# Cross-attention block: the four transposes of a finished head are put ahead of the step's scores in every attention step

**Trace summary.** How to read it: one execution, slowest core, us unless ns; L and a number is a source line. 1 busy time by engine, 2 the same in 40 slices (tenths; PEclk the granted TensorE clock), 3 DMA queues, 4 the chain that set the end, 5 groups by cost and what they waited for, 6 DMA issues and landing times.

```text
span 1128.3 us, 16213 instructions
## 1 busy us (share of the span) xinstructions
PE 1106.7 (98%) x5516; PEld 897.7 (80%) x5516; DVE 540.4 (48%) x1016; ACT 411.4 (36%) x1405; POOL 199.8 (18%) x192
## 2 busy tenths in 40 slices
PE   6999999999999999999999999999999999999998
PEld 5777777787777777888888888888888888888887
DVE  6986877878878674444114214124114124114222
ACT  3258887877878882321111111111111111111110
POOL 6325445455455330000000000000000000000000
PEclk8999999999999999999999999999999999999999
DMA  7443232331431433233002002002002001101000
GB/s 219 156 138 107 76 120 93 97 120 58 123 129 47 155 113 112 94 131 113 1 1 112 0 0 112 0 0 106 5 0 77 34 0 74 37 0 46 28 0 37
DMA packets 49541, 80.98 MB, mean 72 GB/s; under 512 B 21035, under 2 KB 21035, under 8 KB 47467
## 3 DMA queue, kind: packets, MB, share of 16 engines
q1 hardware_dynamic: 49515, 80.65, 21.7%
HBM read 49.57 MB, written 22.68 MB: 64 GB/s over the span
## 4 chain that ended last, share of the span: by engine, by line
PE 88%; DVE 6%; ACT 3%; issue 1%; DMA 0%; POOL 0%; SPq 0%; DVEq 0%; ACTq 0%; POOLq 0%
PE bank L415 26%; PE bank L417 25%; PE bank L416 25%; PE bank L541 5%; PE bank L561 4%; PE bank L579 2%; ACT probs L755 2%; PE bank L426 2%; DVE x_tok L800 1%; DVE neg_max L905 1%; DVE q_pair L816 1%; ACT q_pair L706 1%; DVE q_pair L813 1%; DVE q_pair L821 0%; DMA probs_t<-in_ctx 0%
## 5 line engine op out<-in xcount | busy, mean ns | idle before, releaser
L725 ACT ACTIVATE h_f<-bank,vec 128x512 f32<-128x512 f32 x128 | 88.2, 690 | 581.7 <-PE bank L417 581.7
L883 DVE CAST h_hi<-h_f 128x512 fp32r<-128x512 f32 x128 | 54.6, 426 | 473.2 <-ACT h_f L725 471.2
L755 ACT ACTIVATE probs<-bank,neg_max 128x120 f32<-128x120 f32 x512 | 177.8, 363 | 63.8 <-DVE neg_max L905 61.6
L415 PE MATMUL bank<-x_hi,w_hi 128*128 128x512 f32 x512 | 199.7, 390 | 0.0
L416 PE MATMUL bank<-x_hi,w_lo 128*128 128x512 f32 x512 | 199.2, 389 | 0.0
L417 PE MATMUL bank<-x_lo,w_hi 128*128 128x512 f32 x512 | 199.2, 389 | 0.0
L415 PE MATMUL bank<-h_hi,w_hi 128*128 128x512 f32 x512 | 199.2, 389 | 0.0
L416 PE MATMUL bank<-h_hi,w_lo 128*128 128x512 f32 x512 | 199.2, 389 | 0.0
L417 PE MATMUL bank<-h_lo,w_hi 128*128 128x512 f32 x512 | 199.2, 389 | 0.0
L396 POOL TENSOR_TENSOR probs<-probs,row_inv 128x480 f32<-128x480 f32 x128 | 127.1, 993 | 201.5 <-DVE row_inv L890 201.3
L905 DVE TENSOR_REDUCE neg_max<-bank 128x4 f32<-128x480 f32 x128 | 83.6, 653 | 63.2 <-PE bank L541 61.4
(11 more groups left out here) (100 smaller groups left out, 1306.5 us busy)
## 6 DMA issues: line engine op xcount, KB each, us to landing
x_tok<-in_x SPq DMA_DIRECT2D x8, 1024.0 KB, 5.8
xT_now<-in_xT SPq DMA_DIRECT2D x8, 1024.0 KB, 4.8
x_scratch<-x_out SPq DMA_DIRECT2D x32, 256.0 KB, 2.1
x_in<-x_scratch SPq DMA_DIRECT2D x8, 1024.0 KB, 5.3
w_raw<-in_w SPq DMA_DIRECT2D x32, 256.0 KB, 2.9
x_res<-x_in SPq DMA_DIRECT2D x8, 1024.0 KB, 4.6
out_y<-w_raw SPq DMA_DIRECT2D x32, 256.0 KB, 2.1
k_pair<-k_scratch SPq DMA_DIRECT2D x128, 60.0 KB, 2.0
```

The costliest lines, as they stand in the source:

```text
L415: pe.matmul(out, hi, moving_hi, start=start, stop=False)
L725: act.activation(h_f[:, m % 2, :], hidden_bank(b, m)[:, :], ACT.Silu, bias=vec[:, V_B1 + m:V_B1 + m + 1]).then_inc(silu_done, 1)
L755: e = act.activation(probs[:, g % 2, t, h * NK:(h + 1) * NK], s_bank[s % 2][:, h * NK:(h + 1) * NK], ACT.Exp, bias=neg_max[:, g % 2, c:c + ...
L883: dve.tensor_copy(h_hi[:, m % 2, :], h_f[:, m % 2, :]).then_inc(hhi_done, 1)
```

**Starting point.**

| what | value |
|---|---|
| median of 3 runs | 1132.93 us (1130.96 to 1133.43) |
| profiled execution, span | 1128.3 us |
| TensorE matmul busy | 1106.7 us, 98% |
| TensorE weight load busy | 897.7 us, 80% |
| VectorE / ScalarE / GpSimd busy | 540.4 / 411.4 / 199.8 us |
| TensorE in 182 to 224 us (attention) | 41.56 of 42.00 us busy, granted clock 1.00 |
| VectorE, ScalarE, GpSimd in the same 42 us | 34.06, 34.10, 21.69 us busy |
| TensorE in 436 to 1128 us (feed-forward) | 688.89 of 692.00 us busy |
| chain that ended last, by engine | PE 88%, DVE 6%, ACT 3%, issue 1% |

**Task.**

```
q  = layernorm(q_x, ln_q_g, ln_q_b) @ Wq.T
kv = layernorm(kv_x, ln_kv_g, ln_kv_b) @ Wkv.T        # k and v, split into 16 heads of 32
attn = softmax(einsum('bhqd,bhkd->bhqk', q, k) * HD**-0.5)
out = einsum('bhqk,bhkd->bhqd', attn, v)              # back to [8, 512, 512]
x = q_x + out @ Wo.T + bo
h = silu(x @ W1.T + b1)
return x + h @ W2.T + b2
```

**Change tried.** TensorE's two parts at the head of a step, scores and transposes of a finished head, change places in steps 1 to 15 of every batch. Step 0 already had the transposes first. The instructions, their operands and their waits are the same, and the programs of the other engines are untouched.

```diff
-                    for part in (transposes_of_head, scores) if s == 0 else (scores, transposes_of_head):
+                    for part in (transposes_of_head, scores):
                         if tail and part == transposes_of_head:
                             times_v(s)
                         part(s)
```

**Estimate beforehand.** TensorE was taken to bound the attention, through work and waits for slackless chains its own scores start. Terms of 1.2 to 1.6 us a batch, 8 to 11 over seven batches, gave 1142 us, range 1136 to 1146.5 (8 in 10).

**After the run.** The kernel now needs 1.6% more time.

The kernel became slower: 1149.03 us, median of 4 runs (1148.3 to 1151.01), against 1132.12 us before on the same chip; the ratio is 1.0155 (95% interval 1.0143 to 1.0167). The spans of the two profiled executions are 1128.3 and 1146.3 us, 18.0 apart; the second belongs to the execution timed at 1148.3 us.

The account below looks back on a forecast made before the run.

Parts of the forecast that it names:

- the four terms: Four places paying in each attention batch: the boundary, step 1, step 6, steps 8 to 13; together 1.2 to 1.6 us.
- TensorE waits for chains that its own scores start, and they have no slack: Attention: once or more a batch TensorE waits for a chain one of its scores started; later scores lengthen the batch.
- Step 15 and the scores of step 0: Batch boundary: later scores in step 15 delay VectorE's low half of the next queries, which releases step 0's scores; 0.38 us.
- Step 6 and the normalized input: Step 6's scores start VectorE's chain to the normalized input, for which transposes already wait; 0.38 us a batch.
- Step 1 and the output projection of step 5: Step 1's transposes, put first, wait 0.44 us for the division; later scores reach step 5's output projection; about 0.4 us.
- the list of places that pay: The prediction's four paying places in a batch: the boundary, step 1, step 6, and between steps 8 and 13.
- Steps 8 to 13: Transposes wait for divisions again and GpSimd's low halves come later; 0.4 us a batch, some 0.1 to 0.3 given back.
- Something is given back where transposes follow transposes: Between steps 8 and 13, some 0.1 to 0.3 us a batch returns as transposes then follow transposes.
- The other side: Chains have slack, transposes fill scores' wait for exponentials: about 0.3 us a batch back, 1131 us; over 0.2% faster, chance 0.06.

Follow-up runs that it names:

- the short division: The kernel after the change, with GpSimd dividing only the first of four heads per tile: 1138.39 us against 1132.42 for the kernel before, ratio 1.0057.

**Why the direction was right and the size too small.**

The main cause of the 16.9 us (1132.12 to 1149.03 us) is that the scores of five steps in each batch, 3, 6, 10, 11 and 15, start later by one set of transposes, 0.36 to 0.44 us from start to start. Each is the first link of a chain over VectorE, ScalarE or GpSimd that TensorE already waited for at its other end, or nearly so. With the transposes first in these five steps alone (and in step 0, as before) the kernel took 1146.38 us against 1132.42, 14.0 us more. With them first everywhere but in these five it took 1136.73 against 1131.25, so leaving the five out of the full change saves 11.4 us. A second, smaller cause is that transposes put first wait for GpSimd's division: with the order changed in steps 1, 5, 9 and 13 alone the kernel took 1137.12 us against 1132.42.

The predicted time was 1142 us, with 1136 to 1146.5 as its range, which the measured 1149.03 us left at the top. The mechanism and three of the four terms held. The chain that starts in step 3 was left out, and those of steps 10 and 11 went into one guess that was too small.

For the terms, a batch is cut at five starts of TensorE where it waits for another engine: the query projection of step 13, the scores of step 0, the output projection of step 5, the first transposes of the input (end of step 7) and the next query projection of step 13.

- **TensorE waits for chains that its own scores start, and they have no slack: right.** The distance from the scores of step 3 to the output projection that they hold up was 5.60 us before and 5.68 after: the same chain, started later. In six steps in which nothing that binds hangs on the scores (2, 4, 7, 8, 12, 14) the new order cost nothing clear of noise: 1132.27 us against 1132.42.
- **Step 15 and the scores of step 0, put at 0.38 us a batch: right.** The stretch from the query projection of step 13 to the scores of step 0 grew from 8.03 to 8.39 us. The profile named ScalarE's exponentials as the releaser; the prediction read the queries instead, since the exponentials that were needed were done. With the order changed in the six harmless steps the profile names those queries for the same wait of 0.2 us, and the last exponential ends after the scores have started.
- **Step 6 and the normalized input, put at 0.38 us: right.** The stretch from the output projection to the first transposes of the input grew from 6.94 to 7.32 us. TensorE's idle time before the transposes went from 0.22 to 0.56 us.
- **Step 1 and the output projection of step 5, put at 0.4 us: the term was right, but another is missing beside it; the stretch grew by 0.83.** The term held the wait of step 1's transposes for GpSimd's division. With the order changed in steps 1, 5, 9 and 13 alone the stretch from the scores of step 0 to the output projection grew by 0.46 us. The step that failed is the list of places that pay: the scores of step 3 weren't on it, so their later start was put at nothing. They start a chain (row maxima, exponentials, VectorE's inverse sums, maxima of step 4 and the low half of the next queries) that ends at the output projection of step 5. With the order changed in steps 3, 6, 10, 11 and 15 the stretch, which holds only step 3 of them, grew by 0.45 us with no wait for a division. The two nearly add up.
- **Steps 8 to 13, put at 0.4 us less 0.1 to 0.3 given back: too small, it was 0.93.** Waits for the division made 0.18 us of it (the order changed in 1, 5, 9 and 13 alone). With the order changed in step 11 alone the stretch grew by 0.42 us: the maxima of step 11 stand ahead of the inverse sums of step 10, and these release four instructions of GpSimd in a row, two divisions and two low halves, the last of which the query projection of step 13 needs; the profile shows 0.30 us idle there. Steps 10 and 11 together made 0.75, so step 10 some 0.33, a difference and not a run of its own: VectorE scales the next part of the input only after that step's row maxima, and the last transposes of the input then wait. The prediction had put all of this into one guess and not followed the scores of steps 10 and 11 one by one.
- **Something is given back where transposes follow transposes: not seen.** In step 8, from the transposes of the input through scores and transposes of the head to the second matmul of the output projection, it is 1.62 us before (218.89 to 220.51) and 1.61 after (226.43 to 228.04). The records of single groups change, but not their sum.

In sum the prediction had 1.2 to 1.6 us a batch, and the trace 2.50: the chain of step 3 (0.4) and the stretch from 8 to 13 (0.93, where 0.1 to 0.3 net was allowed) are the difference. The three sets of steps by themselves cost 1.96, 0.62 and 0.01 us a batch, 2.59 together, so hardly anything comes from their acting on each other. The other side, that the transposes would fill a wait for the exponentials and make the kernel faster, failed with its premise: the wait in step 0 was not for exponentials, and its order wasn't changed.

**What to carry to other kernels.**

When two parts of an engine's program change places, work out the cost of every place, not of the average step: the part that moves back delays everything that hangs on it by the length of the part now ahead of it, and this is paid once for each chain that ends in a wait. List the waits of the engine over one whole period, follow each back to the instruction of that engine that started it, and count all of them, also those whose wait is just short of showing (a start that sits right behind another engine's end). Changing the order in one set of steps at a time, with the period cut at the waits, tells which steps pay; here five of fifteen steps cost 14.0 us alone, of 16.9 in all, and six cost nothing clear of noise.

**What the runs showed of the hardware.**

VectorE and GpSimd slow each other down in one place. VectorE normalizes the input of a batch with four instructions (128 x 512, float32, SBUF to SBUF), each of 0.53 to 0.54 us. In the kernels before and after the first of the four starts while GpSimd's division of 0.99 us is running and takes up to 0.857 us; the four take 2.22 to 2.23 us in each of six batches. With a division of 0.39 us that ends before the first starts, they take 1.90 to 1.91, and none of the 24 took over 0.543 us. In the first batch GpSimd is slowed too: in the kernel after, VectorE starts its first at 83.33 us and GpSimd its division at 83.49; the division took 1.20 us instead of 0.99, and one of the four normalizing instructions 1.208. The normalization lies on a path that TensorE waits for: with the short division the stretch from the output projection of step 5 to the first transposes of the input fell from 7.32 to 6.99 us, the same 0.33 us.

The Trainium skill, in "SBUF — State Buffer", SBUF: two separate sides, describes a pair of ports that GpSimd shares with VectorE instructions in a 2-port mode or with two SBUF inputs; whoever starts first holds it for its whole instruction while the other is blocked. The rows bear that out in kind, and in the first batch for both engines; no run shows in which mode the normalization runs. In size the record is shorter than a simple sum: the division runs from 223.66 to 224.65 us in the kernel after and VectorE's first instruction starts at 224.07, so a wait to the end of the division and then a full instruction would give about 0.58 + 0.53 = 1.11 us, an estimate, and that instruction took 0.855. The rows don't show at which point of its record an instruction first needs the ports, so this neither confirms nor refutes a full block.
